# Group-norm statistics after the residual projection: a sum carried by VectorE's addition and squares summed on ScalarE, in place of bn_stats

### What does this kernel compute?

```python
def _gn(v, G=32, eps=1e-05):
    g = v.reshape(B_, G, C_ // G, H_, W_)
    m = jnp.mean(g, axis=(2, 3, 4), keepdims=True)
    s = jnp.var(g, axis=(2, 3, 4), keepdims=True)
    return ((g - m) / jnp.sqrt(s + eps)).reshape(v.shape)
...
x = x + _L0_conv_ref(_gn(x), ...)   # attention; ends with out @ proj_w.T + proj_b
x = x + _L1_conv_ref(_gn(x), ...)   # deformable convolution
```

### What does the change do?

VectorE's addition becomes a `tensor_tensor_reduce` that also leaves the sum of its 512 results per partition in `moments[:, 0, step]`. ScalarE, once the rows are finished, squares them into a scratch tile (`hat`, unused in this stage) and leaves the sum of squares in `moments[:, 1, step]`. After the last step VectorE reduces both sets of 32 sums and divides by the number of pixels, in place of bn_aggr and two small operations. The loop over the steps is written out, 32 steps, on both engines.

```diff
-        bn = sb("d_bn", [P, PIX // 512, 6])
+        moments = sb("moments", [P, 2, H // COLS])
...
 (ScalarE, at the head of each image)
+                for ai in range(NA):
+                    act.wait_ge(a_read, count(b * NA + ai + 2))
+                    if ai >= 3:
+                        act.wait_ge(sq_ready, count(b * NA + ai - 2))
+                    act.sem_inc(act_passed, 1)
+                    nc.scalar.activation(hat[:, ai % 3].rearrange("p r k -> p (r k)")[:, 0:COLS * W],
+                                         x1[:, ai * (COLS * W):(ai + 1) * (COLS * W)], ACT.Square,
+                                         accum_out=moments[:, 1, ai:ai + 1]).then_inc(sq_ready, 1)
                 act.wait_ge(g_sq, count(2 * b + 1))
                 nc.scalar.activation(gv[:, 1:2], gv[:, 0:1], ACT.Sqrt).then_inc(g_root, 1)
...
 (VectorE)
-                with dve.Fori(0, NA // 2) as i:
-                    for par in range(2):
-                        ai = 2 * i + par
-                        a = b * NA + ai
-                        dve.wait_ge(a_done, count(a + ATTS))
-                        dve.wait_ge(b_added, count(a + 1))
-                        rows = x1[:, bass.ds(ai * (COLS * W), COLS * W)]
-                        nc.vector.tensor_tensor(rows, sum_ps[:, par], rows, ALU.add).then_inc(a_read, 1)
-                        dve.wait_ge(a_read, count(a + 2))
-                        nc.vector.bn_stats(bn[:, bass.ds(ai, 1), :].rearrange("p a b -> p (a b)"), rows) \
-                          .then_inc(x1_ready, 1)
-                dve.wait_ge(x1_ready, count(NA * (b + 1)))
+                for ai in range(NA):
+                    a = b * NA + ai
+                    dve.wait_ge(a_done, count(a + ATTS))
+                    dve.wait_ge(b_added, count(a + 1))
+                    dve.sem_inc(dve_passed, 1)
+                    rows = x1[:, ai * (COLS * W):(ai + 1) * (COLS * W)]
+                    nc.vector.tensor_tensor_reduce(out=rows, in0=sum_ps[:, ai % 2], in1=rows, scale=1.0, scalar=0.0,
+                                                   op0=ALU.add, op1=ALU.add,
+                                                   accum_out=moments[:, 0, ai:ai + 1]).then_inc(a_read, 1)
+                dve.wait_ge(a_read, count(NA * (b + 1) + 1))
                 dve.sem_inc(dve_passed, 1)
-                nc.vector.bn_aggr(mv[:], bn[:].rearrange("p a b -> p (a b)")).then_inc(g_step, 1)
-                dve.wait_ge(g_step, count(3 * b + 1))
-                nc.vector.tensor_copy(ex[:, 0:1], mv[:, 0:1]).then_inc(g_step, 1)
-                nc.vector.scalar_tensor_tensor(out=ex[:, 1:2], in0=mv[:, 0:1], scalar=mv[:, 0:1], in1=mv[:, 1:2],
-                                               op0=ALU.mult, op1=ALU.add).then_inc(g_step, 1)
+                nc.vector.tensor_reduce(mv[:, 0:1], moments[:, 0], AX.X, ALU.add).then_inc(g_step, 1)
+                dve.wait_ge(sq_ready, count(NA * (b + 1)))
+                dve.sem_inc(dve_passed, 1)
+                nc.vector.tensor_reduce(mv[:, 1:2], moments[:, 1], AX.X, ALU.add).then_inc(g_step, 1)
+                dve.wait_ge(g_step, count(3 * b + 2))
+                nc.vector.tensor_scalar(ex[:], mv[:], 1.0 / PIX, None, ALU.mult).then_inc(g_step, 1)
```

More of the change, by code:

```diff
@@ L999, in deformable @@
         b_added = sem("b_added")
-        x1_ready = sem("x1_ready")
+        sq_ready = sem("sq_ready")
         g_step = sem("g_step")
```

### What did one profiled run look like?

One profiled execution on the slowest core, in us unless ns is written; L12 is line 12 of the kernel. 1 busy time (PEld: TensorE's weight loads), 2 busy tenths in 40 slices (PEclk: granted clock), 3 DMA queues, 4 the chain that ended last, 5 costly groups with the idle time before them and its releaser, 6 DMA issues.

```text
span 3150.9 us, 78127 instructions
## 1 busy us (share of the span) xinstructions
PE 2720.6 (86%) x22424; PEld 2186.8 (69%) x22424; DVE 2677.2 (85%) x6553; ACT 1781.7 (57%) x3476; POOL 1273.8 (40%) x1837
## 2 busy tenths in 40 slices
PE   1888888999999999999676999989987879999999
PEld 0555555556555655656566888988876778889888
DVE  3788888888888888888666999989987779999998
ACT  0788888888888888888342333433212333344331
POOL 3333332323333333332435444653560554554541
PEclk9999999999999999999888999999999899999999
DMA  7898897889888888889664445444444544444443
GB/s 183 150 166 159 163 163 134 138 142 144 138 144 136 143 139 141 140 141 143 192 202 123 130 144 151 138 136 141 122 148 144 173 125 127 140 129 125 136 114 109
DMA packets 429629, 453.44 MB, mean 144 GB/s; under 512 B 80781, under 2 KB 346397, under 8 KB 428420
## 3 DMA queue, kind: packets, MB, share of 16 engines
q1 hardware_dynamic: 414276, 442.74, 63.7%
q0 software_dynamic: 15168, 8.36, 2.2%
HBM read 294.58 MB, written 156.62 MB: 143 GB/s over the span
## 4 chain that ended last, share of the span: by engine, by line
DVE 25%; issue 9%; DMA 7%; PE 5%; POOL 3%; DVEq 1%; POOLq 1%; ACT 1%; SPq 0%; ACTq 0%
DVE prod L1731 18%; DMA vring<-vals 3%; DVE tt L1715 2%; PE sum_ps L1529 1%; DMA vring<-attended 1%; DMA o_sel<-off_out,pos 1%; DVE my L1710 1%; DVE x L1742 1%; POOL gath L1311 1%; PE wt_ps L1459 1%; DVE x L1646 1%; PE om_ps L1444 1%; PE sum_ps L1481 1%; PE sum_ps L1430 1%; DVE reach L1667 1%
## 5 line engine op out<-in xcount | busy, mean ns | idle before, releaser
L753 ACT ACTIVATE prob<-sbias,nmax 128x256 f32<-128x256 f32 x2048 | 904.0, 501 | 203.0 <-DVE nmax L846 200.6
L846 DVE CUSTOM_DVE_ANT_0 sbias<-s_ps,nbias 128x256 f32<-128x256 f32 x2048 | 768.0, 420 | 212.3 <-PE s_ps L638 201.4
L1731 DVE TENSOR_TENSOR prod<-vring,wt_ps 128x1920 f32<-128x1920 f32 (+3 forms) x512 | 900.9, 1812 | 14.1 <-DMA vring<-vals 12.0
L1481 PE MATMUL sum_ps<-ident,prod 128*128 128x128 f32 x6400 | 751.2, 275 | 24.9 <-DVE prod L1731 24.5
L651 PE MATMUL pt_ps<-ident,prob 128*128 128x128 f32 x4096 | 644.3, 280 | 141.1 <-ACT prob L753 138.0
L1481 PEld LDWEIGHTS sum_ps<-ident,prod 128*128 128x128 f32 x6400 | 719.4, 142 | 66.3 <-DVE prod L1731 42.3
L651 PEld LDWEIGHTS pt_ps<-ident,prob 128*128 128x128 f32 x4096 | 447.3, 140 | 285.1 <-DVE probT L855 133.4
L1583 ACT ACTIVATE hat<-off,one_col 128x576 f32<-128x576 f32 x128 | 140.2, 1095 | 619.3 <-DVE tt L1715 619.3
L571 POOL CAST parts<-qk 128x1024 bf16<-128x1024 f32 x64 | 66.3, 1036 | 869.5 <-ACT qk L746 869.5
L638 PE MATMUL s_ps<-stack 96*128 96x256 bf16 x2048 | 396.1, 274 | 9.0 <-DMA stack<-parts_dram 7.8
L855 DVE COPY probT<-pt_ps 128x512 f32<-128x512 f32 x512 | 351.8, 687 | 12.0 <-PE pt_ps L651 12.0
(11 more groups left out here) (183 smaller groups left out, 3444.4 us busy)
## 6 DMA issues: line engine op xcount, KB each, us to landing
stack<-parts_dram SPq DMA_DIRECT2D x768, 128.0 KB, 7.6
vring<-vals SPq DMA_DIRECT2D x270, 320.0 KB, 3.0
parts_dram<-parts SPq DMA_DIRECT2D x64, 768.0 KB, 6.6
off_out<-off SPq DMA_DIRECT2D x64, 432.0 KB, 4.0
strips<-x SPq DMA_DIRECT2D x68, 256.0 KB, 3.7
far_sums<-nothing SPq DMA_DIRECT2D x64, 256.0 KB, 2.1
attended<-on SPq DMA_DIRECT2D x256, 64.0 KB
x<-x SPq DMA_DIRECT2D x64, 256.0 KB, 4.7
```

Source lines behind the costliest of these rows:

```text
L753: ins = nc.scalar.activation(prob[:, n % 4, half, :], sbias[:, n % SBIAS, half, :], ACT.Exp, bias=nmax[:, n % SBIAS, half:half + 1], scale ...
L846: ins = nc.vector.tensor_tensor_reduce(out=sbias[:, n % SBIAS, half, :], in0=s_ps[:, n % 2, half, :], in1=nbias[:, h, half, :], scale=1.0, ...
L1481: mm = nc.tensor.matmul(sum_ps[:, par, r * H:(r + 1) * H], prod[:, r % 2, dx, dy * C:(dy + 1) * C], ident[:], start=(r + dx + dy == 0), st ...
L1731: nc.vector.tensor_tensor(prod[:, r % 2, first:last].rearrange("p a (t c) -> p (a t) c", c=CG), vring[:, at:at + wide].rearrange("p a (t c ...
```

### What were the times without the change?

| | us |
|---|---|
| median of 3 runs | 3149.86 |
| lowest and highest run | 3148.06, 3168.16 |
| profiled execution, its own time | 3152.57 |
| its span in the trace | 3150.9 |
| TensorE busy | 2720.6 (86%) |
| VectorE busy | 2677.2 (85%) |
| ScalarE busy | 1781.7 (57%) |
| GpSimd busy | 1273.8 (40%) |
| residual projection, image 1: first addition starts at | 1543.0 |
| residual projection, image 2: last addition starts at | 2400.8 |

### Did it help?

The kernel needs nearly the same time, 0.42% less.

Over 20 runs of each, the kernel after took 3150.06 us (median; 3134.85 to 3154.68) and the kernel before 3164.85 us (3147.73 to 3168.26). The ratio is 0.9958, 95% interval [0.9944, 0.9973]: 0.4% faster. The runs of both kernels fall into two clusters, 14 to 16 us apart by their medians and in unequal shares (8 lower and 12 upper runs before, 5 and 15 after), with 13.8 us between the kernels in the lower cluster and 15.3 in the upper, so the ratio and the lengths of the changed stages are read here, not one median against another.

The account below looks back on a forecast made before the run. The prediction took DMA to bound the residual projection's first image and VectorE the second, with TensorE next once bn_stats leaves. It summed 3149.9 - 8 - 0.5 to about 3141 us, range 3130 to 3151.

Parts of the forecast that it names:

- the second image's additions (8 us): Residual projection, second image: with bn_stats off VectorE, 31 steps each save 0.27 us, about 8 us.
- the tails (nothing): After each image's last addition: the aggregation goes, a wait for the last square comes; about even.
- the time that the sum started from: Whole kernel before the change, taken as 3149.9 us.
- Direction and place: Whole kernel: about 3141 us, 0.3% less, with about 8 us from the second image's residual projection; within 1% at 0.95.
- The first image gains 0 to 1 us because DMA holds it: Residual projection, first image: DMA engines, busy throughout at share 1.04, hold back the freed VectorE; gain 0 to 1 us.
- TensorE's group becomes the limit: Residual projection, second image: TensorE's 1.16 us group sets the pace, an estimated 1.20 us a step with the hand-over.
- the counter-case: Second image stays at 1.47 us a step, while square or table reload costs about 2 us per tail: 3154 us.
- the 0.5 in the sum: Residual projection, first image: 0.5 us subtracted in the total, for a gain taken as 0 to 1 us.
- VectorE's step at an estimated 0.9 us: Residual projection, second image: without the 0.69 us bn_stats, VectorE's step falls to 0.9 us, the carried sum costing nothing extra.
- ScalarE has room: Residual projection: ScalarE is idle (0.00 us) and passes 512 columns in 586 ns, so squaring fits.
- the other half of the counter-case: Both tails: last square and its sum, or ScalarE's table reload before the square root, lie open at about 2 us each.

### Why the prediction had the mechanism and undersized the gain

The main cause: in the second image VectorE's addition and bn_stats, one after the other, were the slowest step of the residual projection, and the change took bn_stats off it. With bn_stats left out and VectorE's old loop kept, the 32 additions of that image took 35.74 us against 46.05 before; the whole change gives 35.65. That is 10.4 of the 13.4 us by which the changed stages became shorter; the tails, from the last addition to the shift, give 2.2 and the first image's additions 0.8. The mechanism was forecast; what failed are two terms of the forecast's sum, the second image's additions (8 us) and the tails (nothing), and the time that the sum started from.

- **Direction and place: held.** The forecast was 8.9 us faster (3149.9 to 3141, 0.28%), 8 us of it in the second image's additions; measured 0.42%, interval 0.27 to 0.56%. Faster, and within 1%.
- **The first image gains 0 to 1 us because DMA holds it: held.** Its additions went from 48.28 to 47.46 us, DMA's share stayed over 1.0 at 332 GB/s (328 before, over the same stretch), and VectorE fell idle instead. With three quarters of the attention rows' loads left out in that image, the change was worth 8.8 us there (45.86 to 37.07). The Trainium skill, page "DMA: Bandwidth & Descriptors", section Specifications, states about 358 GB/s per core, half of what a stack gives to two cores, as the limit of HBM. The 332 measured here, on one core at a full share, lies 7% under it, which agrees; no run here shows that HBM, and not the DMA engines, sets it.
- **TensorE's group becomes the limit at 1.20 us a step, worth 8 us: right limit, wrong size.** The forecast took the 1.16 us that a group of eight matmuls filled in the trace before, and added 0.04 for the hand-over. The 1.16 runs from the group's first matmul's start to its last one's modelled end. Groups that follow without a wait overlap there: four took 4.18 us, 1.05 each. With the waits left, the step came to 1.15 us (35.65 / 31), and before it was 1.49 over the whole image (46.05 / 31), not the 1.47 of two steps picked from the middle. The term was 10.4 us and not 8. Part of that size is the execution's: in one with fewer loads in the first image and the same instructions in the second, the second's additions took 37.20 us, 1.20 a step, and the term would be 8.8.
- **Loads or hand-overs keep the second image at 1.47 us, the counter-case: didn't happen.** Its step came to 1.15 us, and TensorE's waits for attention rows in the 32 us from 2358 were 2.1 us in all.
- **The tails come out about even: missed.** Each became 1.1 us shorter (5.94 to 4.84 and 4.83 us). The square and its accumulator's read take the time of bn_stats, but two reductions and a scaling of 0.2 us each replace the 1.02 us aggregation and the two small operations behind it, and the averaging matmul took 0.38 us in place of 0.58. This is the second term that failed: 2.2 us where nothing was booked (the 0.5 in the sum was for the first image).
- **VectorE's step at an estimated 0.9 us, ScalarE has room: held.** The addition with a sum took 0.69 us and its accumulator's read 0.08, under the estimate. A square of 512 columns took 0.63 us and its read 0.19, in a step of 1.15. The reading behind the estimate was wrong, though: 420 ns for 256 columns, of an addition that carries a minimum in the attention stage, is 1.64 ns a column and not "no dearer" than the plain addition's 0.67 us for 512, 1.31 ns. That the sum cost no more per column is what this run showed, not that row.
- **A reload of ScalarE's table between square and square root, or the last square, at some 2 us a tail, the other half of the counter-case: the reload happens, and is hidden.** It takes 1.28 us after the last square and ends 0.48 us before the square root starts; that one follows VectorE's last operation ahead of it. The Trainium skill, page "ScalarE: Activation LUTs", section "What ACT_TABLE_LOAD costs", states about 1283 ns for the load and about 1380 ns for a drain, 2.66 us a switch. The load agrees; of the drain this trace shows nothing, as the load starts 0.01 us after the accumulator's read has ended. By the 2.66 us of the Trainium skill an estimated 0.9 us would have shown in each tail; the measurement decides.
- **What the forecast did not see:** the loop that the change writes out. With the loop written out and bn_stats kept, the second image's additions fell from 46.05 to 41.61 us: a step went from 1.47 to 1.32 us, and with the loop went 57 ns of register work ahead of each of its two operations. But the parts do not add: with bn_stats off, the old loop gives 35.74 and the written-out one 35.65. Both shorten VectorE's step, and only what lies above TensorE's pace counts.
- **The absolute time:** 3141 us was counted from a median of three runs, 3149.86; over 20 runs the same kernel's median is 3164.85. The 3150.06 us measured has to be held against that one. That it lies only 9 us from 3141 is luck: a start 15 us too low offset a gain that by the medians was 14.8 us and not 8.9.

What stays open: the whole-run ratios of the two kernels with bn_stats and a written-out loop (0.9971 and 0.9973) stand for 8 to 9 us, and the stages of their traces for 4.7 and 5.9; the intervals hold both. The spans of these two traces, 3157.8 and 3156.1 us, are even longer than the 3150.9 of the kernel before, and the traces show where: 13 us in the stretch from the first image's shift to the second's first addition (770.4 and 771.1 us against 757.5). Nearly all of that is one multiplication on VectorE, 1.05 us long in the median, late in the first image, while GpSimd adds the bias to the second image's rows. With the loop written out and bn_stats kept (VectorE, then GpSimd's additions in the same stretch):

```profile
2311.22 18.47 DVE L1708 TENSOR_TENSOR my<-hat,mf 128x864 f32<-128x864 f32 x1
...
2305.49 23.28 POOL L1269 TENSOR_TENSOR x<-x,bproj_sb 128x512 f32 x19
```

and in the kernel before:

```profile
2312.69 1.57 DVE L1710 TENSOR_TENSOR my<-hat,mf 128x864 f32<-128x864 f32 x1
```

In three of the seven traces this multiplication took 18.5 to 18.8 us and ended 0.9 us after the last of GpSimd's additions; in the other four, both kernels compared here among them, it took 1.2 to 1.8. So single spans or totals can differ by 13 us for a reason outside the change. What decides it in an execution wasn't tried.

### What carries over to other kernels?

Two visits to the same loop can have two limits: read the change's worth from each visit's own DMA share and waits, and expect the gain only where the engine you relieve is the one waited for. When the limit passes to TensorE, take its pace from groups that follow without a wait, not from the length of one group's row. And when a change bundles two things that shorten the same engine's step, try each alone: their gains are not to be added.

### What did the runs show of the hardware?

- A VectorE operation in a loop with a computed address has 57 ns of register work on its queue before it, and with it stood 0.10 us further from the operation that it depended on (0.81 us against 0.71, start to start). This is invisible in VectorE's busy time.
- Carrying a sum along is nearly free on VectorE: with the accumulator's read (0.08 us) and bn_stats behind it, a step took 1.33 us, without the sum 1.32.
- A VectorE operation can last for as long as GpSimd goes on beside it: a multiplication of two SBUF tiles, 1.05 us in the median, took 18.5 to 18.8 us in three traces and ended 0.9 us after the last of a run of GpSimd's additions. It counts as busy time of VectorE.
